# Products of the identity in TensorE's waits and behind its slot units, in a float32 conv and attention hybrid

## The diff under test

A helper, `keep_busy(products, bank)`, issues matmuls of the 128x128 identity (in the rounded float32 form `ident_r`) with the identity repeated four times, 512 columns, into a PSUM bank that nobody reads at that time. They are placed ahead of waits of TensorE (before LayerNorm tiles, before evicted channels, before the slot units, in the attentions ahead of the last turn back) and one behind each of the 24 slot units of a pair. A few waits are moved ahead of such products or split, so that the bank is free. Nobody reads the results, and everything else is unchanged.

```diff
--- before.py
+++ after.py
@@ -682,9 +682,16 @@
 
                 return mm(o, a, ident_r[0:a.shape[0], 0:a.shape[0]], start=True, stop=True)
 
-            def ln_transposes(it, L, tiles, src):
+            def keep_busy(products, bank):
+
+                for _ in range(products):
+                    mm(ps[:, bank, :], ident_r[:], ident_r[:].unsqueeze(1).to_broadcast([128, 4, 128]),
+                       start=True, stop=True)
+
+            def ln_transposes(it, L, tiles, src, idle, bank):
 
                 for t in range(tiles):
+                    keep_busy(idle[t], bank)
                     pe.wait_ge(*L.at(it, t + 1))
                     n = rows_of(t) if tiles == TILES else 128
                     for hf in range(2):
@@ -713,6 +720,8 @@
 
                 def turn_back(g):
                     w, tiles, _ = groups[g]
+                    if g == len(groups) - 1:
+                        keep_busy(2, 7)
                     pe.wait_ge(*A["oe"].at(it, g + 1))
                     for i in range(tiles):
                         last = tp(ps[0:w, O_BANKS[g % 2], 128 * i:128 * i + 128], OT[:, g % 2, w * i:w * i + w], ident[:])
@@ -744,8 +753,9 @@
             for it in range(PAIRS):
 
                 loaded(pe, "l0_wqkv", "l0_qrel")
-                for last in ln_transposes(it, ln1["yn"], TILES, yn1):
+                for last in ln_transposes(it, ln1["yn"], TILES, yn1, (0, 3, 3, 3, 6) if it == 0 else (0,) * TILES, 7):
                     last.then_inc(ln1["tr"].sem, 1)
+                keep_busy(7, 7)
                 pe.wait_ge(*ln1["yT"].at(it, 4))
 
                 def with_bias(w, cols):
@@ -813,14 +823,22 @@
                           [(yT[0:96 + k, k, c:c + n], l0_wqkv[0:96 + k, k, 2 * DIM:3 * DIM]) for k in range(2)]
                           ).then_inc(v_mm.sem, 1)
                 qk_tile(4)
+                pe.wait_ge(*v_ev.at(it, 4))
+                keep_busy(7, 3)
                 pe.wait_ge(*qk_hi.at(it, 2 * TILES))
                 pe.wait_ge(*qk_lo.at(it, 4 * TILES))
                 for u in range(16):
                     slot_unit(u)
+                    keep_busy(1, 3)
+                keep_busy(2, 3)
+                pe.wait_ge(*b_high.at(it, 1))
+                for t in range(TILES):
+                    keep_busy(3, 3)
+                    pe.wait_ge(*b_low.at(it, t + 1))
                 pe.wait_ge(*b_high.at(it, TILES))
-                pe.wait_ge(*b_low.at(it, TILES))
                 for u in range(16, 24):
                     slot_unit(u)
+                    keep_busy(1, 3)
                 pe.wait_ge(*sl_hi.at(it, 24))
                 pe.wait_ge(*sl_ev.at(it, 24))
 
@@ -907,13 +926,15 @@
                         o = ps[0:96, hf, col0_of(t):col0_of(t) + n] if t < 4 else ps[0:96, (2, 5)[hf], 0:128]
                         last = tp(o, yn[0:n, t, HALF * hf:HALF * hf + HALF], ident[0:n, 0:n])
                 last.then_inc(a0["otr"].sem, 1)
+                keep_busy(3, 7)
                 channels_ready(a0["oT"], a0["oV"])
                 out_proj(a0, TILES, l0_wproj, 3)
 
 
                 loaded(pe, "l0_w1", "l0_w2")
-                for last in ln_transposes(it, ln2["yn"], TILES, yn):
+                for last in ln_transposes(it, ln2["yn"], TILES, yn, (2, 3, 3, 3, 3), 7):
                     last.then_inc(ln2["tr"].sem, 1)
+                keep_busy(4, 7)
                 channels_ready(ln2["yT"], ln2["yV"])
                 pe.wait_ge(*a0["res"].at(it, TILES))
                 for m in range(6):
@@ -924,6 +945,7 @@
                     kloop(ps[:, 6 + m // 3, 128 * (m % 3):128 * (m % 3) + 128],
                           [(l0_w1[:, k, 128 * m:128 * m + 128], yT[0:96, k, WCOLS:PCOLS]) for k in range(2)]
                           ).then_inc(m1_mm.sem, 1)
+                keep_busy(4, 0)
                 pe.wait_ge(*m1_ev.at(it, 12))
                 for t in range(TILES):
                     n, c = rows_of(t), col0_of(t)
@@ -935,6 +957,7 @@
 
                 loaded(pe, "dft_w", "dft_r", "l1_w1", "l1_w2", "idft")
                 pe.wait_ge(*prep.at(0, NPREP))
+                keep_busy(1, 7)
                 pe.wait_ge(*m2_ev.at(it, TILES))
                 for g in range(2):
                     r = slice(64 * g, 64 * g + 64)
@@ -1001,19 +1027,28 @@
                         pe.wait_ge(*ka.at(it, u // 2 + 1))
 
                 def out_transposes(A):
+                    keep_busy(2, 7)
                     pe.wait_ge(*A["at"].at(it, A["at"].count))
                     for t in range(NAT):
                         for hf in range(2):
                             last = tp(ps[0:96, hf, 128 * t:128 * t + 128], a_tok[:, t, HALF * hf:HALF * hf + HALF],
                                       ident[:])
                     last.then_inc(A["otr"].sem, 1)
+                    keep_busy(3, 7)
                     channels_ready(A["oT"], A["oV"])
 
                 loaded(pe, "l2_wqkv", "l2_wproj")
-                for last in ln_transposes(it, ln3["yn"], NAT, yn):
+                for last in ln_transposes(it, ln3["yn"], NAT, yn, (3, 3, 3, 3), 6):
                     last.then_inc(ln3["tr"].sem, 1)
+                keep_busy(3, 6)
                 channels_ready(ln3["yT"], ln3["yV"])
                 qkv(qkv2_mm, l2_wqkv)
+                pe.wait_ge(*sq2.at(it, 2))
+                pe.wait_ge(*ra2.at(it, 3))
+                for t in range(1, NAT):
+                    keep_busy(3, 2)
+                    pe.wait_ge(*qk2_ev.at(it, 4 * t))
+                keep_busy(4, 2)
                 pe.wait_ge(*qk2_hi.at(it, 2 * NAT))
                 pe.wait_ge(*qk2_ev.at(it, 4 * NAT))
                 pe.wait_ge(*v2_ev.at(it, NAT))
@@ -1058,8 +1093,9 @@
                 out_proj(a2, NAT, l2_wproj, 3)
 
 
-                for last in ln_transposes(it, fq_b, NAT, yn):
+                for last in ln_transposes(it, fq_b, NAT, yn, (9, 6, 3, 3), 7):
                     last.then_inc(ln4["tr"].sem, 1)
+                keep_busy(3, 7)
                 channels_ready(ln4["yT"], ln4["yV"])
                 pe.wait_ge(*a2["res"].at(it, NAT))
                 for m in range(6):
@@ -1069,6 +1105,7 @@
                           ).then_inc(f1_mm.sem, 1)
 
                 for m in range(6):
+                    keep_busy(1, 0)
                     pe.wait_ge(*(hq_even, hq_odd)[m % 2].at(it, m // 2 + 1))
                     if m == 0:
                         pe.wait_ge(*f1_ev.at(it, 4))
@@ -1080,8 +1117,10 @@
 
 
                 loaded(pe, "l3_wqkv", "l3_wproj")
-                for last in ln_transposes(it, ln5["yn"], NAT, yn):
+                pe.wait_ge(*f1_ev.at(it, 6))
+                for last in ln_transposes(it, ln5["yn"], NAT, yn, (10, 3, 3, 3), 4):
                     last.then_inc(ln5["tr"].sem, 1)
+                keep_busy(3, 4)
                 channels_ready(ln5["yT"], ln5["yV"])
                 qkv(qkv3_mm, l3_wqkv)
                 pe.wait_ge(*qk3_ev.at(it, 4 * NAT))
@@ -1123,8 +1162,9 @@
 
 
                 loaded(pe, "e_gatew")
-                for last in ln_transposes(it, ln6["yn"], NAT, a_tok):
+                for last in ln_transposes(it, ln6["yn"], NAT, a_tok, (2, 3, 3, 3), 7):
                     last.then_inc(ln6["tr"].sem, 1)
+                keep_busy(3, 7)
                 channels_ready(ln6["yT"], ln6["yV"])
                 pe.wait_ge(*a3["res"].at(it, NAT))
                 for t in range(NAT):
```

## What the kernel has to compute

```python
x = x + window_attention(ln(x), rel_pos)      # 12 heads of 16, windows of 14x14, softmax
x = x + gelu(ln(x) @ w1 + b1) @ w2 + b2
x = irfft2(softshrink(relu(rfft2(x) @ w1 + b1) @ w2 + b2)) + x
x = x + block_attention(ln(x))                # q, k = rms(.), rotated; causal blocks of 64
x = x + quantised_ffn(ln(x))
x = x + attention(ln(x))                      # 12 heads, 256 keys
y = mixture_of_experts(ln(x))                 # top 2 of 8, silu(a) * u, down
```

## Baseline

| what | value |
|---|---|
| time, median of 3 | 825.0 us (819.51 to 825.06) |
| profiled execution: its own time / its span | 829.66 us / 827.9 us |
| mean granted TensorE clock | 0.86 |
| TensorE matmul busy | 678.9 us (82%), 4158 instructions |
| VectorE busy | 454.9 us (55%) |
| ScalarE busy | 310.0 us (37%) |
| GpSimd busy | 231.7 us (28%) |
| share of the chain that ended last | PE 69%, DVE 14%, ACT 7%, issue 5%, POOL 3% |

### One profiled run, no edit

One profiled execution on the slowest core, in us unless ns is written; L12 is line 12 of the kernel. 1 busy time (PEld: TensorE's weight loads), 2 busy tenths in 40 slices (PEclk: granted clock), 3 DMA queues, 4 the chain that ended last, 5 costly groups with the idle time before them and its releaser, 6 DMA issues.

```text
span 827.9 us, 11333 instructions
## 1 busy us (share of the span) xinstructions
PE 678.9 (82%) x4158; PEld 537.5 (65%) x4158; DVE 454.9 (55%) x1155; ACT 310.0 (37%) x637; POOL 231.7 (28%) x254
## 2 busy tenths in 40 slices
PE   1977978786975897887978987956994699999997
PEld 0577766473852675576756665832773588888886
DVE  3166759536447564176760246456655266666665
ACT  4555522014533463355522106424652232323230
POOL 5130013104322101030013114522001575747562
PEclk9966978986995798775998967986997799999999
DMA  9312010000000000120000130000000212112001
GB/s 226 106 57 67 2 55 2 26 14 0 1 2 0 1 1 1 36 87 1 2 1 1 39 116 28 1 1 0 1 2 0 72 72 72 72 70 74 1 1 38
DMA packets 15174, 27.92 MB, mean 34 GB/s; under 512 B 3028, under 2 KB 10469, under 8 KB 14096
## 3 DMA queue, kind: packets, MB, share of 16 engines
q1 hardware_dynamic: 14672, 27.04, 10.5%
q0 software_dynamic: 448, 0.17, 0.1%
HBM read 22.92 MB, written 4.27 MB: 33 GB/s over the span
## 4 chain that ended last, share of the span: by engine, by line
PE 69%; DVE 14%; ACT 7%; issue 5%; POOL 3%; DMA 1%; SPq 1%; DVEq 0%; ACTq 0%; POOLq 0%
PE ps L701 32%; PE ps L1164 5%; PE ps L683 4%; PE ps L992 3%; PE ps L849 3%; POOL rstd L539 2%; PE ps L1167 2%; PE ps L718 2%; DVE yn L1510 2%; PE ps L1115 1%; PE ps L695 1%; PE ps L1098 1%; PE ps L841 1%; PE ps L802 1%; PE ps L881 1%
## 5 line engine op out<-in xcount | busy, mean ns | idle before, releaser
L539 POOL TENSOR_TENSOR rstd<-veps,half_neg 128x1 f32<-128x1 f32 x57 | 31.0, 551 | 351.4 <-DVE veps L1515 351.4
L1573 DVE TENSOR_REDUCE neg_max<-ps 98x2 fp32r<-98x392 f32 (+3 forms) x168 | 96.1, 577 | 50.0 <-PE ps L1033 16.6
L1225 ACT ACTIVATE shared_work<-ps 128x512 f32<-128x512 f32 (+2 forms) x144 | 75.8, 531 | 79.6 <-PE ps L849 55.3
L701 PE MATMUL ps<-yP,w_high 128*128 128x512 f32 x288 | 83.0, 397 | 4.0 <-POOL w_low L642 2.9
L653 POOL TENSOR_TENSOR h_low<-he,h_high 128x512 fp32r<-128x512 f32 x48 | 61.8, 1290 | 64.2 <-DVE h_high L1843 49.9
L1429 ACT ACTIVATE silu<-ps 128x512 f32<-128x512 f32 x48 | 28.7, 599 | 117.0 <-PE ps L701 117.0
L701 PE MATMUL ps<-w_l_wqkv,yT 96*128 96x192 f32 (+3 forms) x208 | 64.8, 475 | 3.5 <-DVE yT L1549 3.5
L1839 DVE TENSOR_TENSOR he<-ps,silu 128x512 f32<-128x512 f32 x48 | 33.1, 690 | 62.6 <-ACT silu L1429 44.6
L701 PEld LDWEIGHTS ps<-yP,w_high 128*128 128x128 f32 x288 | 53.3, 190 | 17.2 <-issue 4.4
L695 PE MATMUL ps<-ident,yn 128*96 128x128 f32 (+1 forms) x88 | 24.8, 401 | 45.7 <-DVE yn L1510 34.0
L701 PE MATMUL ps<-yP,w_low 128*128 128x512 f32 x192 | 60.0, 394 | 0.0
(11 more groups left out here) (272 smaller groups left out, 1486.4 us busy)
## 6 DMA issues: line engine op xcount, KB each, us to landing
e_raw<-in_e_gu SPq DMA_DIRECT2D x8, 1152.0 KB, 5.1
e_down<-in_e_down SPq DMA_DIRECT2D x8, 288.0 KB, 5.4
rel_scratch<-shared_rows SPq DMA_DIRECT2D x8, 248.1 KB
x_in<-in_x SPq DMA_DIRECT2D x3, 480.0 KB, 3.2
w_l_wqkv<-in_l_wqkv SPq DMA_DIRECT2D x3, 432.0 KB
w_l_w<-in_l_w SPq DMA_DIRECT2D x2, 576.0 KB, 5.9
shared_k_tok<-in_f_w SPq DMA_DIRECT2D x2, 576.0 KB, 5.1
shared_rows<-rel_scratch SPq DMA_DIRECT2D x16, 64.3 KB
```

Source lines behind the costliest of these rows:

```text
L539: nc.gpsimd.tensor_tensor(rstd[:, t:t + 1], veps[:, t:t + 1], half_neg[:, t:t + 1], ALU.pow).then_inc(L["rstd"].sem, 1)
L701: last = mm(o, lhsT, rhs, start=i == 0, stop=i == len(pairs) - 1)
L1225: nc.scalar.activation(PT[0:rows, u % RING, 0:cols], ps[0:rows, T_BANKS[u % 2], 0:cols], ACT.Exp, scale=-1.0).then_inc(A["ex"].sem, 1)
L1573: last = v.tensor_reduce(neg_max[r, i, 0:n], ps[r, S_BANKS[i % 2], c0:c0 + n * w].rearrange("p (n w) -> p n w", w=w), AX.X, ALU.min)
```

## Timing with the edit

The edit saved 4.2% of the run time.

With the change the kernel takes 788.5 us (median of 6, 787.2 to 795.8) against 825.0 us (median of 6). The ratio is 0.9575, 95% interval 0.9528 to 0.9622: 4.2% faster. A second set of runs gave 792.9 us against 825.0 us, ratio 0.9585 (0.9523 to 0.9646).

A forecast was written before the change was run, and what follows sets the result against it. It took a chain of small stages, with TensorE often setting the end at half clock, as the bound. Saving 46 us, less up to 11 us for slot products and a few us overshoot, gave net about 35 us: 790 us, range 765 to 816.

The forecast's parts named there:

- TensorE's own work that sets the end of a stage: Chain of small stages, such as inverse DFT (8.88 us) and QKV (5.47 us): TensorE work at half clock would halve.
- nothing from LayerNorm, evictions, GpSimd or the experts: Products do not make LayerNorm, evictions or GpSimd faster; the last 127 us, at clock 0.99, gain nothing.
- VectorE's weight preparation: First pair: VectorE's weight preparation hides what the MLP would gain; no separate size given.
- 40% of 232 us: Low-clock time over the kernel: about 93 us taken as TensorE work setting the end, halved at full clock, saving 46 us.
- the products behind the short slot units: Slot units of both pairs: 48 added products cost up to 11 us where TensorE binds, fewer where evictions do.
- few us: Waits other than those at the slot units: products that overshoot them give back a few us.
- The price of a product: Each added 512-column product: 0.22 us at full clock, double at half; about 91 us for some 415, taken in by waits.
- The danger it named: Same stretches stay at half clock: products cost 0.43 us, half outlast waits, slot units double; about 850 us; slower by over 1%: 0.11.

## Looking back

### Why the prediction was right, and where a term of it was off

**The mechanism.** The main cause of the 36.5 us is that the products of 512 columns hold TensorE's granted clock at 2.4 GHz through waits in which it fell to 1.2 GHz before: the mean granted clock went from 0.86 to 0.976, and the time at the lower level from 232 us to 38 us. Cutting the same 415 products to 8 columns, with every instruction and wait in its place, brought the clock back to 0.866 and the time to 838.4 us. So neither the moved waits nor the mere presence of more instructions saves anything; together they cost 14.8 us. The Trainium skill, "TensorE: Matmul & The Clock Gate", section "What's actually happening", states it as "the default state is throttled, and activity releases the throttle"; the pair of runs with wide and narrow products agrees (0.976 against 0.866).

**Where the gain lies.** The prediction expected it in TensorE's own work that sets the end of a stage, and nothing from LayerNorm, evictions, GpSimd or the experts. That held. The 32 products of the inverse DFT went from 8.88 to 5.47 us. The prediction took them to be at half clock throughout; by the trace they began at full clock and had a mean of 0.60. Followed from one VectorE instruction to the same one in the other trace, the ten parts ahead of the experts gained between 1.5 and 5.7 us each; up to the gate of the second pair 40.5 us of the profiled span had been gained, and the experts added 0.0. It also said that VectorE's weight preparation would hide the gain of the MLP in the first pair: there the gain was 12.0 us ahead of the MLP and 11.2 us behind it, while the MLP of the second pair gained 3.2 us.

**The size of the sum.** It took 40% of 232 us as work that sets the end and halves, 46 us, less 11 us for the products behind the short slot units, which is already the 35 us net. The "few us" that it gave back for products that outlast other waits were named but taken as nothing. The total came in, 790 us against 788.5 us, but both sides of the sum were larger. The narrow products price the cost side: in their place and at half clock they add 0.20 us behind a unit, nearly what a wide one adds at full clock (0.23 us), and that kernel was 14.8 us slower than the one before. Against it the wide products save 46 to 50 us. By an estimate from these runs the clock gives back about 50 us and the products and moved waits take some 15 us. In the two profiled executions 185 us less at the lower level (223 to 38 us) went with 46 us less span, a quarter of it, where work that TensorE bounds throughout would give back a half; so about half of that time was such work. The 40% had no row behind it and came out near, and that the errors of the two sides cancel is in part luck.

**The price of a product was right.** The prediction took 0.22 us at full clock, and 0.43 us at half, from a product with a bfloat16 identity. The identity product of the change, in rounded float32, takes 0.23 us in a row at full clock (three in 0.69 us ahead of each LayerNorm tile) and 0.43 us at half clock (the starts at 189.98, 190.40 and 190.83 us). Two readings make it look dearer. 15 products in 4.25 us are 0.28 us each, but that row has waits in it. And behind a slot unit the chain gives a product 0.30 us, or 0.56 us at half clock, but the unit beside it is then shorter than it is alone: a unit of four takes 0.45 us alone and 0.68 us with the product at full clock, 0.87 and 1.28 us at half. The product adds 0.23 or 0.41 us. All 415 are some 95 us at full clock, by this estimate, against the 91 us of the prediction. The Trainium skill, same page, section "Back-to-back issue gap", gives N / 2.4 + 2.5 ns for an isolated gap, by an estimate from it 216 ns for 512 columns, and the 0.23 us are close to that. By the same section of the Trainium skill the spacing in a stream of weight loads and matmuls is set by both, with about 131 ns at 512 columns; each product here has a weight load of its own and takes 0.23 us, and the measurement decides.

**The step that was treated too simply: the products behind the slot units.** A slot unit is a short group of three or four turning products, 24 for a pair. The prediction booked the 48 products behind them as a cost of up to 11 us. That is their price at full clock, 48 times 0.23 us, but they are also part of what holds the clock. Without them, with everything else in place, the kernel took 791.8 us, against 788.5 and 792.9 us with them; the intervals overlap, so that a gain is not shown. Without them the clock falls among the units (0.65 from 45 to 50 us, then 0.50), but late: the first 16 took 9.49 us without the products and 10.4 us with them. What the products bring back comes after: a shorter filled wait (4.25 instead of 5.21 us for the same 15 products) and attention heads that start at full clock instead of half.

**The danger it named was real, and it depends on the wait ahead.** The strongest way to end slower was a clock that stays at half, with products that outlast their waits and slot units that double, 850 us. The part with the slot units came about where their waits were empty, and by half and not double. With the products behind the units alone, and none in any wait, a unit went from 0.87 to 1.28 us, and the kernel took 842.8 us, 19 us more than before; 48 times 0.41 us are 20 us. With only the two waits of the slot stage left empty and all other stages filled, the units were again 1.28 us, and 28 us of gain shrank to 8 us (797.3 us without, 816.6 us with products behind the units). A product that follows each short unit did not bring the clock back in a single slot stage of these runs, and behind an empty wait it did not keep it either: in the run with these products alone it was full for the first three units of the first pair and then fell. Behind a filled wait it can keep it. Even that is not certain: in one profiled execution of the full change the clock fell at 340 us inside the units of the second pair, with the products there, and the span was 794.6 instead of 787.3 us. Executions of the changed kernel spread from 786.8 to 796.4 us over the two sets, seven up to 790.1 us at a mean clock of 0.974 to 0.978 and three from 795.7 us on at 0.963 to 0.968, and this place accounts for the difference of the two that were profiled. Why it fell in one and not in the other no run here tells.

**What it left on the table.** Products that outlast their wait are a cost that the sum called "a few us". They are seen on the chain: ahead of the QKV products of the first pair three of them (0.69 us) before each tile and not LayerNorm itself now end the wait, 3.68 us for the stage instead of 3.37 us, and behind the rotation of the block attention the transposes start 0.56 us after the last eviction that they need, against 0.10 us before. Their sum over the kernel was not measured; fewer of them in each place was not tried, nor were the moved and split waits without any product.

### What to carry to other kernels

Read the granted clock by stage: where TensorE is at half clock and its work is on the chain, filling its waits with wide products that nobody reads can pay, and a quarter of the time taken away from the lower level is what it gave here (46 us of span for 185 us, wide against narrow products). Fill whole waits first, and judge products between short units only once the wait ahead of them is filled: the same 48 products were worth about nothing behind a filled wait and cost 19 us behind an empty one. Take the price of a filler from what it adds: the same stretch with and without it, or a row of fillers with no wait inside (0.23 us at full clock here, 0.41 to 0.43 us at half), and not from its own row on the chain, which read 0.30 and 0.56 us between other matmuls. Compare its count with the wait at the place, since what outlasts the wait is on the path.

### What the runs showed of the hardware

- TensorE can be busy without a gap by the profile and stay at half clock: 60 turning products of 98 or 128 columns ran for 13.05 us at 0.50, and in a stretch where every fourth or fifth matmul had 512 columns it was at 0.50 for 10 us with a busy time of 5.00 in 5.00 us. The busy share does not tell the clock; the granted clock has to be read beside it.
- What a product adds between other matmuls is less than its row on the chain says. A unit of four turning products at half clock took 0.87 us alone, 1.07 us with an 8-column product and 1.28 us with a 512-column one, so that the products added 0.20 and 0.41 us; the row of the wide one read 0.56 us, and the four beside it 0.72 us.
- Whether the clock holds through the slot units differs from one execution to the next of the same program, and that alone was 7 us of 790 us.
